# Moving loads, products and row buffers of a selective state-space layer between engines and places in the order

## The chip, the cores and the metric

The kernel runs on all 8 cores of one Trainium2 chip. Each core computes one quarter of the tokens of one of two sequences; the cores exchange nothing. The metric is the device time in microseconds of the slowest core. Besides its own 512 tokens a core must know the state that the earlier tokens leave, so it also computes a part of the work for up to three earlier chunks of 512 tokens.

## The reference

Two layers with residuals, each after a layernorm. The first is a state-space layer with D = 256 channels and N = 16 states:

```python
xc = silu(causal_conv(x, conv_w, 4 taps) + conv_b)
delta = softplus(xc @ Wd.T + bd);  B = xc @ Wb.T;  C = xc @ Wc.T
A = -exp(log_a)
h = exp(A * delta) * h + delta * xc * B      # per token, channel and state
y = sum_n h[n] * C[n]
out = x + (y * sigmoid(x @ Wg.T + bg)) @ Wo.T + bo
```

The second is a mixture of 8 experts of 352 hidden units, two of them chosen for each token, plus a shared expert.

## The kernel before, in words

Channels lie on the 128 partitions in DH = 2 halves; a chunk is CH = 512 tokens. Chunks 0, 1 and 2 are earlier tokens in reversed order, chunk 3 is the core's own. For earlier tokens only the state they leave matters: with R the running sum of delta, that state is, for each n, the sum over tokens of exp(-A R) times u times B[n], where u = delta * xc. For its own tokens the core scans.

The work falls into 64 units, each 1024 columns of work. **Near** units (q 0 to 15) take chunk 0, one for each n. **Far** units (q 16 to 47) take chunks 1 and 2, one for each n and half h. **Own** units (q 48 to 63) take chunk 3, one for each n. A unit has a decay, made by ACT (L921 for far, L925 for near and own), an input u * B[n], and what DVE does with both: a multiplication with a running sum (L1199 near, L1202 far) or a scan (L1217 own). In own units the state is then multiplied with C[n] (POOL L730 for n up to 12, DVE L1231 for the others) and summed by PE (L1571, L1576). `h_first` (L1252) adds near and far sums and starts the own units. After them come the gate, the output projection and the experts.

The input u * B[n] is made in one of three ways, by table. On PE as a product of the transposed u with a diagonal matrix of B[n] (L1537), where the diagonal is made by POOL (L681) or ACT (L901); in the form called scaled, ACT multiplies the transposed u (L899) and PE only transposes. On POOL (L719 far, L722 near and own) or on DVE (L1188 far, L1191 near) it is one multiplication of u with the row B[n], which a DMA on SP's queue has spread over all partitions (L621). Rows lie in the buffers `Bb`; a load waits until the input that used the buffer before is made. Whichever of decay and input PE does not write lies in PSUM, in one of three slots, and the other in a ring of 5 buffers in SBUF.

Chunks 1, 2 and 3 are prepared beside the units: transposition of the normalised tokens ("turn"), convolution ("conv", DVE L1042 and L1045 or PE L1437), silu, projection "z" (PE L1446, L1448), softplus ("soft", ACT L810, L812), "delta" (DVE L1060), "u" (POOL L695), "R" (DVE scan L1076, or L1073 where the chunk is in the table R_Z: it reads z from PSUM in place of a constant in SBUF), "br" (the rows of B and C, PE L1458, copied by ACT L822, stored to DRAM by SP L598) and "bt" and "ut", the transposed B and u (PE L1388, copied by ACT L831, L835 or DVE L1098, L1103). The order is written out by hand: STEPS says for each engine ahead of which unit a step stands. Engines run their own lists and wait on semaphores. "up" and "down" load expert weights through POOL's queue (L691), "tail" loads the weights behind the gate, "c" the rows of C (L629), on SP's queue. JOB_FILL sets filler matmuls (L1591) ahead of a step on PE, place() the PSUM banks of a step's result.

## Time and profile before

| | us |
|---|---|
| median of 3 runs | 220.3 (218.72 to 220.48) |
| the profiled execution | 221.06 |
| its span, slowest core | 219.3 |
| spans of its 8 cores | 214.5 to 219.3 |
| PE, DVE, ACT, POOL busy | 192.0, 176.9, 165.6, 108.1 |

A busy share is an average over stages with different limits, so it is read by stage below. The releaser that a row names in brackets is what ended the engine's idle time before it. Durations of rows overlap a little on ACT and DVE, since a row includes the start and end of an instruction; on PE, records count two passes of each f32 matmul.

### The profile page before, as it was taken

To read this page: it belongs to the slowest core of one execution; us is meant where nothing else is said; L and a number is where in the kernel's file an instruction comes from. 1 tells how busy PE (TensorE), PEld (TensorE's weight loads), DVE (VectorE), ACT (ScalarE), POOL (GpSimd) and SP (SyncE) were. 2 spreads that over 40 slices of the span, in tenths; PEclk is the share of its full clock that TensorE was granted. 3 is DMA by queue.
4 is the path that set the end of the run, shared out by engine and by line. 5 is a ranking of instruction groups with operands and counts; after the bars stand their busy time and mean duration, and the time that the engine had idled before them with its cause. 6 is when DMAs were issued, how large, how long until landed. Compare 5 with 4: busy or idle time off the path is not lost.

```text
span 219.3 us, 3568 instructions; the slowest of 8 cores (214.5 to 219.3 us)
## 1 busy us (share of the span) xinstructions
PE 192.0 (88%) x1159; PEld 139.4 (64%) x1164; DVE 176.9 (81%) x353; ACT 165.6 (75%) x282; POOL 108.1 (49%) x71
## 2 busy tenths in 40 slices
PE   8799769778997998879979997999968869999993
PEld 3442437335953953367679877999956648866672
DVE  3894598996989995869888789999989645478883
ACT  2768889767976989869997599999993045398850
POOL 1222238365852098199999968999980000000000
PEclk9999999957999999999999999999999999999999
DMA  4947312998594534514442760566200000000003
GB/s 137 300 97 100 86 66 101 166 121 145 120 208 86 128 69 140 120 34 88 100 108 76 170 235 21 101 108 115 49 0 0 0 3 0 0 0 3 1 0 96
DMA packets 9586, 19.17 MB, mean 87 GB/s; under 512 B 1248, under 2 KB 3808, under 8 KB 9568
## 3 DMA queue, kind: packets, MB, share of 16 engines
q1 hardware_dynamic: 7696, 15.25, 28.1%
q0 software_dynamic: 1152, 3.15, 10.2%
q10 hardware_dynamic: 720, 0.55, 1.0%
q8 instruction: 9, 0.15, 0.3%
q14 instruction: 9, 0.07, 0.1%
HBM read 21.31 MB, written 0.79 MB: 101 GB/s over the span
## 4 chain that ended last, share of the span: by engine, by line
PE 54%; DVE 14%; issue 10%; POOL 7%; DMA 7%; ACT 5%; DVEq 0%; POOLq 0%; ACTq 0%; SPq 0%
PE banks L1537 18%; PE banks L1448 5%; DMA Bb<-bc_far 5%; PE banks L1680 5%; PE banks L1693 4%; POOL ring L719 4%; PE banks L1571 4%; PE banks L1388 3%; DVE ring L1202 3%; PE banks L1670 3%; PE banks L1458 3%; PE banks L1663 2%; PE banks L1576 2%; DVE bnst L1007 2%; DVE xin L1217 2%
## 5 line engine op out<-in xcount | busy, mean ns | idle before, releaser
L1537 PEld LDWEIGHTS banks<-diag,uT 128*128 128x128 f32 x512 | 60.4, 195 | 10.3 <-DVE ring L1202 7.4
L1537 PE MATMUL banks<-diag,uT 128*128 128x128 f32 x512 | 62.7, 280 | 4.8 <-DVE ring L1202 4.0
L1202 DVE SCALAR_TENSOR_TENSOR ring<-banks,ring 128x1024 f32<-128x1024 f32 x32 | 37.9, 1220 | 8.4 <-POOL ring L719 5.5
L719 POOL TENSOR_TENSOR ring<-u,Bb 128x1024 f32<-128x1024 f32 x14 | 33.0, 2385 | 13.9 <-DMA Bb<-bc_far 13.9
L1217 DVE TENSOR_TENSOR_SCAN xin<-ring,h_first,banks 128x512 f32<-128x512 f32 (+1 forms) x20 | 23.1, 1206 | 0.9 <-ACT ring L925 0.6
L1199 DVE SCALAR_TENSOR_TENSOR ring<-banks,ring 128x512 f32<-128x512 f32 x32 | 20.5, 683 | 1.9 <-PE banks L1537 1.0
L921 ACT ACTIVATE banks<-R,negA 128x1024 f32<-128x1024 f32 x16 | 17.7, 1114 | 4.5 <-DVE ring L1202 3.3
L925 ACT ACTIVATE ring<-delta_own,negA 128x512 f32<-128x512 f32 x28 | 18.7, 726 | 0.0
L1448 PE MATMUL banks<-xc,wf 128*128 128x512 f32 x32 | 17.7, 679 | 0.0
L921 ACT ACTIVATE ring<-R,negA 128x1024 f32<-128x1024 f32 x16 | 17.3, 1138 | 0.0
L695 POOL TENSOR_TENSOR u<-delta,xc 128x512 f32<-128x512 f32 x6 | 7.6, 1271 | 18.6 <-DVE delta L1060 18.6
L681 POOL TENSOR_SCALAR_AFFINE_SELECT diag<-BT 128x1024 f32<-128x1024 f32 (+1 forms) x13 | 12.5, 966 | 8.2 <-ACT BT L831 7.5
L730 POOL TENSOR_TENSOR xn<-xin,xc 128x1024 f32<-128x1024 f32 x6 | 14.2, 2371 | 3.3 <-DVE xin L1217 3.1
L1366 DVE SCALAR_TENSOR_TENSOR u<-banks,share,u 128x256 f32<-128x256 f32 x30 | 13.0, 477 | 3.6 <-PE banks L1693 2.1
L901 ACT ACTIVATE diag<-ident,BT 128x128 f32<-128x128 f32 x48 | 15.2, 395 | 0.0
L978 ACT ACTIVATE xc<-banks 128x1024 bf16<-128x1024 f32 (+1 forms) x16 | 12.1, 806 | 2.2 <-PE banks L1680 2.1
L925 ACT ACTIVATE banks<-R,negA 128x512 f32<-128x512 f32 x18 | 11.6, 677 | 2.1 <-DVE ring L1199 1.3
L1437 PE MATMUL banks<-xpT,gate 128*128 128x512 f32 x24 | 10.9, 598 | 1.7 <-DVE xpT L1085 1.2
L722 POOL TENSOR_TENSOR ring<-u,Bb 128x1024 f32<-128x1024 f32 x5 | 11.8, 2362 | 0.1
L1693 PE MATMUL banks<-wdT,uT 128*128 128x256 bf16 x96 | 11.8, 272 | 0.0
L1591 PE MATMUL banks<-still 128*128 128x512 bf16 x40 | 10.5, 419 | 1.2 <-DVE still L997 1.1
L1680 PE MATMUL banks<-xc,wuT 128*128 128x512 bf16 (+1 forms) x51 | 11.2, 354 | 0.2
...
## 6 DMA issues: line engine op xcount, KB each, us to landing
...
```

Source lines behind the costliest of these rows:

```text
L719: g.tensor_tensor(sum_in_sbuf(q), u[:, h, a:b], row, ALU.mult).then_inc(input_pool, 1)
L730: g.tensor_tensor(weighed(n), state(n), c_row(n).unsqueeze(1).broadcast_to([P, DH, CH]), ALU.mult).then_inc(weighted_p, 1)
L901: last = s.activation(diag[:, d % DIAGS, k * P:(k + 1) * P], ident[:], ACT.Copy, scale=BT[:, a // P + k, n:n + 1])
L921: last = s.activation(dst, R[:, h, a:b], ACT.Exp, scale=negA[:, h, n:n + 1])
L925: last = s.activation(both(dst)[:, i], src, ACT.Exp, scale=negA[:, i, n:n + 1])
L1199: last = v.scalar_tensor_tensor(out=both(drop)[:, i], in0=both(keep)[:, i], scalar=1.0, in1=both(drop)[:, i], op0=ALU.mult, op1=ALU.mult, ...
L1202: last = v.scalar_tensor_tensor(out=drop, in0=keep, scalar=1.0, in1=drop, op0=ALU.mult, op1=ALU.mult, accum_out=acc[:, 1, h, n:n + 1])
L1217: last = v.tensor_tensor_scan(state(n)[:, h, part], both(dec)[:, h, part], both(inp)[:, h, part], first, ALU.mult, ALU.add)
L1448: last = t.matmul(result("z", c, o), WdT[:, h, o * P:(o + 1) * P], xc[:, c, h], start=False, stop=(h == DH - 1))
L1537: last = t.matmul(sum_in_psum(q)[:, col:col + P], uT[:, a // P + k, i * P:(i + 1) * P], diag[:, d % DIAGS, k * P:(k + 1) * P], start=True, ...
L1680: last = t.matmul(up_bank(j)[:, part], wuT[:, e, h, j * P:(j + 1) * P], xb[:, h, part], start=(h == 0), stop=(h == DH - 1))
L1693: last = t.matmul(down_tile(e, k), hq[:, e % 2, j, k * P:(k + 1) * P], wdT[:, e, j, :], start=(j == 0 and k == told[0]), stop=False, skip_ ...
```

## The change

Row buffers grow from 2 to 3: the third lies in `xin`, where normalised chunks have been read. The ring of near and far units gets a sixth buffer (`pb_more`). DVE makes the input of near n = 12 too, which leaves POOL four near inputs. R of chunks 1 and 2, half 0, reads z from PSUM, in place of both halves of chunk 0. For far n = 1 the row is loaded in two halves, and POOL makes the first 512 columns of its two inputs ahead (`make_early`), as soon as the first half is there. Expert loads, C rows and the tail weights stand at other places of their queues; own diagonals of n = 3, 6, 7, 9 and 13 are made by POOL, where ACT made all from 3 on; near n = 10 and own n = 5 are scaled; PE sums states one unit later. Fillers, banks and side steps change places. In the diff, parts of the tables and unchanged context are left out.

```diff
-RING = 5
+RING, RING_OWN = 6, 5
 DIAGS = 3
-ROWS = 2
+ROWS = 3
 C_RING = 8
 H_RING, P_RING = 4, 3
 
 
 PE_INPUT = {'near': (3, 4, 6, 9, 10, 13, 14), 'far': (0, 5, 7, 9, 10, 12, 13, 15), 'own': (2, 3, 4, 5, 6, 7, 8, 9, 10, 11, 12, 13, 14, 15)}
-DVE_INPUT = {'near': (0, 5, 11, 15), 'far': (3,), 'own': ()}
-DIAG_ACT = {'near': (4, 6), 'far': (0,), 'own': (3, 4, 5, 6, 7, 8, 9, 10, 11, 12, 13, 14, 15)}
-SCALED = {'near': (), 'own': (11, 12, 13, 14, 15)}
-ACT_AHEAD = 1
+DVE_INPUT = {'near': (0, 5, 11, 12, 15), 'far': (3,), 'own': ()}
+DIAG_ACT = {'near': (10,), 'far': (0,), 'own': (2, 4, 5, 8, 10, 11, 12, 14, 15)}
+SCALED = {'near': (10,), 'own': (5, 11, 12, 13, 14, 15)}
+ACT_AHEAD = 2
 POOL_C = (0, 1, 2, 3, 4, 5, 6, 7, 8, 9, 10, 11, 12)
 DIAG_AHEAD = 2
-SUM_LAG, WEIGH_LAG, POOL_LAG = 3, 1, 1
+SUM_LAG, WEIGH_LAG, POOL_LAG = 4, 1, 1
 
 START_FILL, OWN_FILL, UNIT_FILL = 18, 8, 0
-JOB_FILL = {('conv', 1, 1): 7}
-INPUT_FILL = {}
+JOB_FILL = {('conv', 1, 1): 9, ('ut', 0, 0): 1, ('bt', 2, 0): 2, ('turn', 3, 0): 3, ('conv', 3, 1): 3, ('bt', 1, 0): 4}
+INPUT_FILL = {48: 5, 49: 2}
 BATCHES = ((0, 0, 4), (1, 0, 1), (1, 1, 4), (2, 0, 4), (3, 0, 4))
 HEAD = 1
 HALVED = 2
 PE_ROWS = ()
+EARLY = (1,)
+WIDE_FROM = 0
+BANK = {('br', 3, 0): 1, ('br', 1, 0): 0, ('ut', 1, 0): 0, ('bt', 2, 0): 0, ('z', 3, 1): 0, ('ut', 2, 0): 0, ('conv', 2, 1): 1, ('z', 0, 0): 0, ('gate', 3, 0): 0, ('ut', 3, 0): 0, ('z', 1, 1): 1, ('z', 1, 0): 0, ('gate', 3, 1): 1, ('turn', 3, 0): 0, ('bt', 3, 0): 0, ('ut', 0, 0): 0}
 NEAR_SINGLE, NEAR_SBUF = 3, 0
-R_Z = ((0, 0), (0, 1))
+R_Z = ((1, 0), (2, 0))
 PE_CONV = ((0, 1), (1, 1), (2, 1), (3, 0), (3, 1))
 
 
...
-        0: [("std", 0, 0), ("norm", 0, 0), ("decays", 0, 0), ("std", 1, 0), ("turn", 0, 0), ("std", 2, 0), ("silu", 0, 0),
-            ("silu", 0, 1), ("bias", 0, 0), ("turn", 1, 0), ("soft", 0, 0), ("std", 3, 0), ("soft", 0, 1), ("norm", 2, 0),
-            ("norm", 2, 1)],
+        0: [("std", 0, 0), ("norm", 0, 0), ("std", 1, 0), ("norm", 1, 0), ("turn", 0, 0), ("bias", 0, 0), ("decays", 0, 0),
+            ("std", 2, 0), ("silu", 0, 0), ("silu", 0, 1), ("std", 3, 0), ("turn", 1, 0), ("soft", 0, 0), ("soft", 0, 1),
+            ("br", 0, 0), ("norm", 2, 0), ("norm", 2, 1), ("bt", 0, 0)],
         1: [("turn", 2, 0)],
-        2: [("silu", 1, 0), ("silu", 1, 1), ("bt", 0, 0)],
-        4: [("soft", 1, 0)],
-        5: [("std", 4, 0)],
+        2: [("silu", 1, 0), ("silu", 1, 1)],
+        4: [("std", 4, 0), ("soft", 1, 0)],
...
-        5: [("R", 1, 0), ("const", 0, 0)],
-        6: [("shift", 4, 0), ("delta", 1, 1)],
-        8: [("R", 1, 1)],
-        9: [("bt", 1, 0)],
+        0: [("stats", 0, 0), ("shift", 0, 0), ("stats", 1, 0), ("bias", 0, 0), ("norm", 0, 1), ("shift", 1, 0),
+            ("stats", 2, 0), ("head", 1, 0), ("conv", 0, 0), ("shift", 2, 0), ("norm", 1, 1), ("stats", 3, 0),
+            ("shift", 3, 0), ("delta", 0, 0), ("delta", 0, 1), ("R", 0, 0), ("R", 0, 1), ("halo", 3, 0), ("conv", 1, 0)],
+        1: [("ut", 0, 0), ("stats", 4, 0)],
+        2: [("conv", 2, 0)],
+        3: [("delta", 1, 0)],
+        5: [("R", 1, 0)],
+        6: [("delta", 1, 1)],
+        7: [("const", 0, 0), ("R", 1, 1), ("ut", 1, 0)],
+        8: [("shift", 4, 0)],
         11: [("delta", 2, 0)],
-        12: [("delta", 2, 1)],
-        14: [("R", 2, 0), ("norm", 3, 0), ("R", 2, 1), ("ut", 2, 0)],
+        12: [("delta", 2, 1), ("R", 2, 0)],
+        14: [("R", 2, 1), ("ut", 2, 0)],
         15: [("turn", 3, 0)],
...
     "pool": {
-        0: [("up", 0, 0), ("down", 0, 0), ("u", 0, 0)],
-        1: [("u", 0, 1)],
-        3: [("up", 0, 1), ("down", 0, 1), ("u", 1, 0)],
-        7: [("up", 0, 2), ("down", 0, 2)],
-        8: [("u", 1, 1)],
-        13: [("up", 0, 3), ("down", 0, 3), ("u", 2, 0)],
-        15: [("u", 2, 1)],
-        35: [("u", 3, 0)],
-        45: [("u", 3, 1)],
+        0: [("down", 0, 0), ("u", 0, 0), ("u", 0, 1)],
+        6: [("down", 0, 1)],
+        7: [("u", 1, 0), ("up", 0, 0), ("up", 0, 1)],
+        11: [("u", 1, 1)],
+        13: [("up", 0, 2), ("down", 0, 2), ("u", 2, 0), ("down", 0, 3)],
+        15: [("u", 2, 1), ("early", 1, 0), ("early", 1, 1)],
+        33: [("u", 3, 0)],
+        35: [("u", 3, 1)],
+        37: [("up", 0, 3)],
     },
     "sp": {
         0: [("store", 0)],
-        7: [("store", 1), ("tail", 0), ("tail", 1), ("store", 2)],
+        7: [("store", 1), ("store", 2), ("early", 1)],
         15: [("store", 3)],
-        16: [("c", 0), ("c", 1), ("c", 2), ("c", 3), ("c", 4), ("c", 5), ("c", 6), ("c", 7), ("c", 8), ("c", 9), ("c", 10),
-            ("c", 11), ("c", 12), ("c", 13), ("c", 14), ("c", 15)],
+        16: [("c", 1), ("tail", 0), ("c", 6), ("c", 0), ("c", 2), ("c", 4), ("c", 7), ("c", 3), ("c", 9), ("c", 8),
+            ("c", 5), ("c", 11), ("c", 10), ("c", 14), ("c", 15), ("tail", 1), ("c", 12), ("c", 13)],
...
+        slot_at = []
+        for q in range(len(units)):
+            free = range(3 if WIDE_FROM <= q < FIRST_OWN + LAST_WIDE else 2)
+            slot_at.append(min(free, key=lambda i: max([p for p, j in enumerate(slot_at) if j == i], default=i - 3)))
+
         def slot_of(q):
-            return q % 3 if q < FIRST_OWN + LAST_WIDE else q % 2
+            return slot_at[q]
 
...
+        ring_at = []
+        for q, unit in enumerate(units):
+            free = range(RING_OWN if unit[0] == "own" else RING)
+            ring_at.append(min(free, key=lambda i: max([p for p, j in enumerate(ring_at) if j == i], default=i - RING)))
+
         def sum_in_sbuf(q):
-            return ring[:, q % RING]
+            i = ring_at[q]
+            return ring[:, i] if i < 5 else (more_c if i == 6 else pb_more)[:].rearrange("p i t -> p (i t)")
+
+        def ring_free(eng, q):
+
+            before = [i for i in range(q) if ring_at[i] == ring_at[q]]
+            if before:
+                eng.wait_ge(used, before[-1] + 1)
+
+        def last_in_ring(i):
+            return max([q for q in range(len(units)) if ring_at[q] == i], default=-1)
 
...
+        def parts_of(g):
+
+            return 2 if loads[g][0] == "far" and loads[g][1] in EARLY else 1
+
+        def row_there(eng, group, half=False):
             i, k = load_of(group)
-            eng.wait_ge(row_loaded[row_buffer[i]], 16 * (len(loads_before(i)) + 1))
+            eng.wait_ge(*((early_loaded[group[1]], 16) if half else (row_loaded[row_buffer[i]], 16 * (len(loads_before(i)) + 1))))
 
...
+            if (step, c, h) in BANK:
+                a = BANK[step, c, h]
+                b = a + (2 if step in ("turn", "ut") else 1)
+            elif step == "row" and c == 0:
                 a, b = 3, 4
...
-            def load_row(g):
+            def load_row(g, early=False):
                 part, n, count = loads[g]
                 a, b = span(part)
+                cols = slice(0, count * (b - a))
+                if parts_of(g) == 2:
+                    cols = slice(0, CH) if early else slice(CH, FAR)
                 if part == "near" and n < NEAR_SBUF:
                     sp.wait_ge(br_copied[0], 1)
                 else:
-                    for c in chunks(part):
+                    for c in chunks(part)[:1 if early else None]:
                         sp.wait_ge(bc_stored[c], 16)
-                if loads_before(g):
+                if loads_before(g) and (early or parts_of(g) == 1):
                     before, first, rows_before = loads[loads_before(g)[-1]]
                     for k in range(first, first + rows_before):
                         sp.wait_ge(*input_of(last_unit((before, k))))
+                        if before == "far" and k in EARLY:
+                            sp.wait_ge(input_early, DH * (EARLY.index(k) + 1))
                 if part == "near" and n < NEAR_SBUF:
                     src = bcT[n:n + 1, 0, :].unsqueeze(1).broadcast_to([1, P, CH])
                 elif count == 1:
-                    src = bc_rows[part][n:n + 1, :]
+                    src = bc_rows[part][n:n + 1, cols]
                 else:
                     src = bc_rows[part][n:n + 2, :].rearrange("(o r) t -> o (r t)", o=1)
-                if row_buffer[g] >= 2 and not loads_before(g):
+                if row_buffer[g] >= 2 and not loads_before(g) and (early or parts_of(g) == 1):
                     for j in range(2):
                         sp.wait_ge(normed[row_buffer[g] - 1][j], len(tiles_in(row_buffer[g] - 1, j)[0]))
-                sp.dma_start(rows_in(row_buffer[g])[:, 0:count * (b - a)], src if part == "near" and n < NEAR_SBUF else src.partition_broadcast(P)).then_inc(row_loaded[row_buffer[g]], 16)
+                sp.dma_start(rows_in(row_buffer[g])[:, cols], src if part == "near" and n < NEAR_SBUF else src.partition_broadcast(P)).then_inc(early_loaded[n] if early else row_loaded[row_buffer[g]], 16)
 
             def load_c(n):
                 sp.wait_ge(bc_stored[OWN], 16)
@@ -626,6 +663,8 @@
                     sp.wait_ge(u_made[n // DH], DH)
                 if n >= C_RING:
                     sp.wait_ge(*weighted(n - C_RING))
+                elif n >= OWN * DH:
+                    sp.wait_ge(used, last_in_ring(6) + 1)
                 sp.dma_start(c_row(n), bc_own[N + n:N + n + 1, :].partition_broadcast(P)).then_inc(c_loaded[n % C_RING], 16)
 
...
+            def make_early(n, h):
+
+                q = units.index(("far", n, h))
+                pool.wait_ge(u_made[1], DH)
+                row_there(pool, ("far", n), True)
+                ring_free(pool, q)
+                g.tensor_tensor(sum_in_sbuf(q)[:, 0:CH], u[:, h, CH:2 * CH], row_of(("far", n))[:, 0:CH], ALU.mult).then_inc(input_early, 1)
+
             def make_input(q):
                 part, n, h = units[q]
                 a, b = span(part)
                 for c in chunks(part):
                     pool.wait_ge(u_made[c], DH)
                 row_there(pool, (part, n))
-                if q >= RING:
-                    pool.wait_ge(used, q - RING + 1)
+                if part == "far" and n in EARLY:
+                    g.tensor_tensor(sum_in_sbuf(q)[:, CH:], u[:, h, 2 * CH:PRE], row_of((part, n))[:, CH:], ALU.mult).then_inc(input_pool, 1)
+                    return
+                ring_free(pool, q)
...
+                if units[q][0] == "far" and units[q][1] in EARLY:
+                    dve.wait_ge(input_early, DH * EARLY.index(units[q][1]) + units[q][2] + 1)
 
...
```

In the order in which POOL (GpSimd) issues its work, this is the place from the first u of chunk 0 to the u of chunk 1 before; u is delta times xc, `diag` the diagonals of B, `ring` a unit's input, `wuT` and `wdT` the expert weights:

```order
L691 DMA wuT<-w_up 128x1536
L691 DMA wdT<-w_down 128x1536
L695 TENSOR_TENSOR u<-delta,xc 128x512 x2
L681 AFFINE_SELECT diag<-BT 128x512
L722 TENSOR_TENSOR ring<-u,Bb 128x1024 x2
L691 DMA wuT<-w_up 128x1536
L691 DMA wdT<-w_down 128x1536
L695 TENSOR_TENSOR u<-delta,xc 128x512
L691 DMA wuT<-w_up 128x1536
L691 DMA wdT<-w_down 128x1536
```

The same place in the changed kernel:

```order
L732 DMA wdT<-w_down 128x1536
L736 TENSOR_TENSOR u<-delta,xc 128x512 x2
L722 AFFINE_SELECT diag<-BT 128x512
L773 TENSOR_TENSOR ring<-u,Bb 128x1024
L722 AFFINE_SELECT diag<-BT 128x512
L773 TENSOR_TENSOR ring<-u,xin 128x1024
L722 AFFINE_SELECT diag<-BT 128x512
L732 DMA wdT<-w_down 128x1536
L736 TENSOR_TENSOR u<-delta,xc 128x512
L732 DMA wuT<-w_up 128x1536 x2
```

One expert load in place of two stands ahead of u of chunk 0, one in place of two ahead of u of chunk 1, and diagonals stand between the two inputs, the second of which reads a row in the third buffer (`xin`).

On SP's queue, the rows of B for far units before, from the second store of chunk rows on:

```order
L598 DMA bc_far<-bcT 32x512
L621 DMA Bb<-bc_far 128x1024 x8
L598 DMA bc_own<-bcT 32x512
L621 DMA Bb<-bc_own 128x1024
L629 DMA xc<-bc_own 128x512 x6
```

and in the changed kernel:

```order
L630 DMA bc_far<-bcT 32x512 x2
L658 DMA Bb<-bc_far 128x512 x2
L658 DMA xin<-bc_far 128x1024
L658 DMA Bb<-bc_far 128x1024 x2
L658 DMA xin<-bc_far 128x1024
L658 DMA Bb<-bc_far 128x1024 x2
L658 DMA xin<-bc_far 128x1024
L630 DMA bc_own<-bcT 32x512
L658 DMA Bb<-bc_own 128x1024
```

The first far row comes in two halves of 512 columns, and every third row goes to `xin`.

POOL in the own units of the changed kernel, from its second product with C on (before, the 13 products stand there with nothing between them):

```order
L781 TENSOR_TENSOR pb_more<-xin,xc 128x1024
L722 AFFINE_SELECT diag<-BT 128x512
L781 TENSOR_TENSOR xn<-spl,xc 128x1024
L722 AFFINE_SELECT diag<-BT 128x512
L781 TENSOR_TENSOR xn<-xin,xc 128x1024
L781 TENSOR_TENSOR pb_more<-xin,xc 128x1024
L722 AFFINE_SELECT diag<-BT 128x512
L781 TENSOR_TENSOR xn<-xin,more_c 128x1024
```

Three of the four diagonals that now stand between products are seen here; the fourth stands ahead of the product of n = 10.

## Rows read from the trace of the kernel before

**Rows 1.** The head of the page.
```profile
span 219.3 us, 3568 instructions; the slowest of 8 cores (214.5 to 219.3 us)
```

**Rows 2.** Windows of core 0: stretch, length, busy us, granted clock, DMA share, GB/s.
```profile
29.30:77.80 48.50, 41.24 (x222) 27.79 (x221) 44.54 (x99) 39.50 (x70) 25.40 (x21) 0.93 0.66 131
77.80:129.80 52.00, 46.57 (x285) 33.64 (x284) 42.02 (x71) 44.57 (x48) 46.36 (x26) 1.00 0.46 115
129.80:168.00 38.20, 34.26 (x297) 32.72 (x296) 37.24 (x35) 36.66 (x84) 30.58 (x13) 1.00 0.32 59
```
The busy columns are PE, PE's weight loads, DVE, ACT and POOL; a count of instructions follows each.

**Rows 3.** The same of core 2, far stage.
```profile
77.20:125.80 48.60, 45.91 (x287) 33.64 (x285) 41.94 (x71) 44.34 (x48) 45.94 (x25) 1.00 0.41 121
```

**Rows 4.** The chain that ended last, around the first far rows: start, length, what.
```profile
71.09 5.08 DMA Bb<-bc_far
...
85.82 5.93 DMA Bb<-bc_far
```

**Rows 5.** Waits from 77 to 130 us: engine, line, waited for, us in total.
```profile
POOL ring L719 <- DMA Bb<-bc_far: 13.9, 2, 8.4
```

**Rows 6.** Timeline of POOL: start, length, instruction, idle before it and releaser.
```profile
31.00 0.64 POOL L681 TENSOR_SCALAR_AFFINE_SELECT diag<-BT 128x512 f32<-128x512 f32 x1 [7.53 <-ACT BT L831]
...
45.16 2.35 POOL L722 TENSOR_TENSOR ring<-u,Bb 128x1024 f32<-128x1024 f32 x1
...
85.66 1.12 POOL L681 TENSOR_SCALAR_AFFINE_SELECT diag<-BT 128x1024 f32<-128x1024 f32 x1
92.33 4.69 POOL L719 TENSOR_TENSOR ring<-u,Bb 128x1024 f32<-128x1024 f32 x2 [5.55 <-DMA Bb<-bc_far]
...
149.05 2.38 POOL L730 TENSOR_TENSOR xn<-spl,more_c 128x1024 f32<-128x1024 f32 x1
...
161.26 2.36 POOL L730 TENSOR_TENSOR xn<-xin,xc 128x1024 f32<-128x1024 f32 x1
```

**Rows 7.** Timeline of DVE.
```profile
34.06 0.69 DVE L1199 SCALAR_TENSOR_TENSOR ring<-banks,ring 128x512 f32<-128x512 f32 x1 [0.86 <-POOL ring L722]
...
45.56 3.03 DVE L1076 TENSOR_TENSOR_SCAN R<-one,R,delta 128x512 f32<-128x512 f32 x1
...
50.79 0.69 DVE L1060 SCALAR_TENSOR_TENSOR delta<-spl,banks 128x512 f32<-128x512 f32 x1 [0.85 <-ACT spl L812]
...
69.01 1.28 DVE L1076 TENSOR_TENSOR_SCAN R<-one,R,delta 128x512 f32<-128x512 f32 x1
70.21 0.71 DVE L1024 TENSOR_SCALAR xn<-xin,rstd,shift 128x256 f32<-128x256 f32 x2
...
72.03 1.20 DVE L1103 COPY uT<-banks 128x1024 f32<-128x1024 f32 x1
...
86.17 1.69 DVE L1188 TENSOR_TENSOR ring<-u,Bb 128x1024 f32<-128x1024 f32 x1 [1.41 <-DMA Bb<-bc_far]
```

**Rows 8.** Timeline of PE.
```profile
45.68 3.78 PE L1448 MATMUL banks<-xc,wf 128*128 128x512 f32 x4
...
60.42 1.98 PE L1448 MATMUL banks<-xc,wf 128*128 128x512 f32 x4
...
164.79 1.04 PE L1571 MATMUL banks<-ident,xn 128*128 128x128 f32 x8
...
168.02 1.99 PE L1576 MATMUL banks<-xn,ident 128*128 128x256 f32 x8 [0.36 <-DVE xn L1231]
```

**Rows 9.** By line: L1217, the own scans, and its waits; L1191, DVE's near inputs.
```profile
L1217 DVE TENSOR_TENSOR_SCAN xin<-ring,h_first,banks x20: 722/1254/1281, 134.7 to 164.8; 128x512 f32<-128x512 f32 x18, 128x256 f32<-128x256 f32 x2
...
  ACT ring L925: 0.6, 2
...
L1191 DVE TENSOR_TENSOR ring<-u,Bb x4: 1210/1256/2360, 29.3 to 73.1; 128x1024 f32<-128x1024 f32 x4
```

**Rows 10.** Lines L629 (C rows) and L647 (tail weights): us from issue to landing.
```profile
DMA to landing us min/median/max: 4.8/6.3/9.8
...
DMA to landing us min/median/max: 4.6/6.1/7.6
```

More of the change, by code:

```diff
@@ L62 @@
     "pe": {
-        0: [("fill", 0, 2), ("fill", 0, 7), ("turn", 0, 0), ("head", 1, 0), ("conv", 0, 1), ("bias", 0, 0), ("turn", 1, 0),
+        0: [("fill", 0, 2), ("fill", 0, 7), ("turn", 0, 0), ("bias", 0, 0), ("head", 1, 0), ("conv", 0, 1), ("turn", 1, 0),
             ("z", 0, 0)],
@@ L73 @@
         14: [("br", 2, 0), ("bt", 2, 0), ("ut", 2, 0)],
-        16: [("turn", 3, 0)],
+        15: [("turn", 3, 0)],
         18: [("conv", 3, 0)],
         19: [("conv", 3, 1)],
-        24: [("gate", 3, 0)],
+        25: [("gate", 3, 0)],
         26: [("gate", 3, 1), ("z", 3, 0)],
@@ L105 @@
+        38: [("br", 3, 0)],
+        42: [("sigm", 3, 0), ("bt", 3, 0)],
+        47: [("ut", 3, 0)],
     },
     "dve": {
-        0: [("stats", 0, 0), ("shift", 0, 0), ("norm", 0, 1), ("stats", 1, 0), ("bias", 0, 0), ("shift", 1, 0),
-            ("norm", 1, 0), ("stats", 2, 0), ("head", 1, 0), ("shift", 2, 0), ("conv", 0, 0), ("norm", 1, 1),
-            ("stats", 3, 0), ("delta", 0, 0), ("shift", 3, 0), ("R", 0, 0), ("delta", 0, 1), ("br", 0, 0), ("R", 0, 1),
-            ("conv", 1, 0)],
@@ L656, in side @@
                         load_c(i)
+                    if step == "early":
+                        load_row(loads.index(("far", i, 1)), True)
             for g in range(len(loads)):
@@ L1635, in _ @@
                 sum_state(n)
+            if not turned_back:
+                for j in range(2):
+                    turn_states(j)
             for n in range(N - HALVED, N):
```

44 lines of the change are left out of this document (20 added, 24 removed).

## The prediction

> **What bounds the kernel now.** I read these views in this order. The head of the page first [rows 1]: the profiled execution took 221.06 us, its slowest core spans 219.3 us and the quickest 214.5 us, so 1.76 us lie outside the span. Then the windows by stage of core 0 [rows 2]: the front ends at 29.3 us, the near units take 48.5 us, the far units 52.0 us, the own units and the first half of the gate 38.2 us, and what is left (51.3 us) is the output projection and the experts, which the diff does not touch. The reader should see that no engine is full in the far stage (PE 46.6, POOL 46.4, ACT 44.6, DVE 42.0 of 52.0), so something is waited for. Core 2 does the same far work in 48.6 us [rows 3]. So 3.4 of the 4.8 us between the two cores arise in the far stage.
>
> The chain of waits names it [rows 4]: the row of B for the first far units is asked for at 71.09 us, after its store, and lands 5.08 us later; the next row that matters is asked for at 85.82 us, when POOL has finished with a buffer, and lands after 5.93 us. The waits of the far stage [rows 5] put 13.9 us of POOL on such rows in two waits. POOL starts again at 92.33 us after 5.55 us of idleness [rows 6]. DVE shows the other waits [rows 7].
>
> **Far stage, what goes.** With two buffers, the fourth row can be asked for only when the first is read, though POOL and DVE by then need it. With three, rows of n=1, 2 and 3 are outstanding together, and row 4 goes out when n=1 is used (in the time of before at about 81 us instead of 85.8) and needs 5 to 6 us [rows 4], so it is there near 87 us, when POOL ends the diagonal that follows n=2 (85.66 + 1.1, rows 6). The 5.55 us of POOL and the 1.41 us of DVE ahead of its input of n=3 [rows 7] should go. The early half takes two products of 512 columns ahead of the full row: half of POOL's two inputs of 2.36 us each, so 2.4 us, move into the 8 us in which POOL waits for the row. What of this reaches the end? After the waits, the stage is held by the work itself: PE has 46.6 us in it, some of it the fillers ahead of the own units, and gets 3 new filler matmuls ahead of ("conv", 3, 1), under 1 us. Core 2, whose POOL waited little, needs 48.6 us with PE busy for 45.9 [rows 3]. So the bounds are 0 (core 0 stays at 52.0: rows late for another reason) and -5.4 us (52.0 - 46.6, no idle slice of PE left); I take 47.5 us, a little under core 2 because its own POOL still waited: -4.5 us. One expert load moves into this stage (unit 37), 0.6 us of POOL, and u of the own chunk is made at units 33 and 35 instead of 35 and 45. The cover of both is POOL's gain of 2.4 us; without it they would cost 0.6 us.
>
> **Near stage, what goes and comes.** DVE is busy for 44.5 of 48.5 us [rows 2], so it is the engine that counts. Gone: R of chunk 1, half 0, took 3.03 us where the same scan takes 1.28 us at 69.01 [rows 7]. It began at 45.56, while POOL's product ran from 45.16 for 2.35 us [rows 6], and ended at 48.59, one scan's length after that product: it was held for 1.75 us. DVE's near inputs take 1.21 us at least and 1.26 at the median, and one of the four 2.36 us [rows 9], in the same way. The form with z takes one operand from PSUM, as do the scans of the own stage, which run beside a full POOL at 1.25 us at the median [rows 9]; so -1.75. The Trainium skill, "SBUF — State Buffer", section "Who interferes with whom", says that a VectorE instruction with two SBUF inputs and a GpSimd instruction that reads SBUF exclude each other for a whole instruction. The trace agrees, with 3.03 against 1.28 us. That rule speaks against the fifth input on DVE, since this instruction has both operands in SBUF: by it each of the five could lose up to one POOL product, and the sum would be 2.4 us higher for the one that is added. One of the four was held, by 1.15 us, so I cost the new one at 1.21 + 1.15 / 4 = 1.5 us. DVE also gets the copy of uT of chunk 1 (1.20 us) and gives up two normalisations (0.71 us at 70.21, rows 7) and a small BT copy, which I leave out. Waits of DVE that the order should shorten: 0.86 us at 34.06, where POOL's product was late, and 0.85 us at 50.79 [rows 7]. The first came from POOL's 7.53 us of waiting for BT [rows 6], whose copy ACT made only at its unit 2; it is now in unit 0, ahead of the first decay, and one expert load instead of two stands between the near inputs and u of chunk 1. The second follows a projection that PE ran in 3.78 us against 1.98 us for the same at 60.42 [rows 8], as the granted clock stood at 0.93 over the stage: two more fillers stand ahead, but the wait of PE for ACT behind them stays, so I count half. In sum: -1.75 - 0.86 - 0.4 - 0.7 + 1.5 + 1.2 = -1.0 us. Ends: +4.1 (1.2 and 1.2 added, a hold of 2.36, less the 0.7 given up, nothing regained) and -5.2 (1.75 + 0.7 + all 4.0 us in which DVE idles + the 1.15 us of that held input, less 2.4 added). As POOL gives up one product of 2.36 us and does u of chunk 1 earlier, I take a value on the better side of that sum: -2.2 us.
>
> **Own stage.** It is balanced: DVE 37.2, ACT 36.7, PE 34.3, POOL 30.6 of 38.2 us [rows 2], and POOL's 13 products run back to back from 132.6 to 163.62 [rows 6]. Four diagonals leave ACT for POOL: 4 x 0.64 = 2.6 us among those products. POOL's last one then ends 2.6 us later; PE took its sum only at 164.79, and waited 0.36 us ahead of 168.02 [rows 8], a slack of 1.5 us, so +1.1 us. ACT loses about as much as it was late: DVE waited for it for 0.6 us in two waits [rows 9]: -0.6. Net +0.5 us; ends -0.6 and +2.6. SUM_LAG 4 moves a sum one unit back on PE and is costed at nothing: the sum is covered by the inputs of later n; without them a sum's 1.04 us [rows 8] would come late.
>
> Front: bias, normalisations and copies change places on ACT and DVE, and nothing is added; 0, bounded by one copy of 1.20 us [rows 7] either way. The two tail loads leave the near stage for the own stage: costed at nothing while their 7.6 us [rows 10] lie ahead of the projection at 172 us.
>
> **Sum.** 219.3 - 4.5 - 2.2 + 0.5 = 213.1 us of span, + 1.76 = 214.9 us. The median shown (220.3) is 0.8 us under the profiled execution; the forecast has few waits for rows left in it, so I do not lower it by that. It is 2.5% below the median.
>
> **Rivals.** A, larger: POOL is no longer late for anything in the near stage, the 4.0 us of idle DVE go too: near -5.2 instead of -2.2, so 211.9 us. For it: POOL has 23 us idle there [rows 2]. Against: DVE's idle times have several releasers (PE, ACT, POOL).
>
> B, no change: rows do not set the end. Core 2 begins far at 77.2 us, core 0 at 77.8, and needs 48.6; if PE's slots rather than rows hold it there (52.0 to 48.6 = -3.4), the near stage pays +0.8 for DVE's new work, and the own stage +1.5 because its selects are hidden no further than the slack, it is 219.3 - 1.1 + 1.76 = 220.0 us. For it: PE has only 2.7 us idle on core 2 in far. That the third buffer does not do what it says would end here too: far n=3 shares its buffer with near 15, whose product is the last of the near stage, so its request goes out at about 74 and not at 71 us; it is needed at 86, so this costs nothing if it lands within 12 us.
>
> C, slower: the rows of C for n=12 and 13 stand in SP's order behind that of n=15, which waits for product 7, and behind the 776 KB of the tail. Product 7 ended at 151.43 [rows 6]; three selects later it is 153.3, and with three requests of about 0.35 us 154.5. Row 12 lands between 4.8 and 9.8 us later [rows 10] if the transfers run side by side, and up to 7.6 + 9.8 = 17.4 us later if in turn: 159.3 to 171.9. Product 12 is due at 161.26 + 2.6 = 163.9. So it loses 0 to 8.0 us, and 214.9 + 8.0 = 222.9 us. It decides from a delay of 7.6 us on. For it: everything behind (copy of y, turn, projection) waits for product 12. Against: 16 rows of 256 KB land in 6.3 us at the median.
>
> **Numbers.** A measurement of this kernel tells 1% from no change, so faster is under 218.1 and slower over 222.5 us. Forecast 0.56, A 0.16, B 0.16, C 0.12. C is slower in two thirds of its cases (0.08) and else within 1% (0.04); B is within 1% but for 0.02. So faster 0.74, same 0.18, slower 0.08. The range takes in A's time and most of B: 210.8 to 219.6 us; outside lie C, the far end of B, and a little under A.
>
> **What would show it.** In the changed profile: DVE's first reduction of 1024 columns at about 75.6 us and h_first at about 123 us on every core; no wait of POOL for bc_far over 1 us after the first; R of chunk 1, half 0, at 1.27 us; POOL's products in own ending 2.6 us later after h_first than now; the cores within 2 us of each other. Wrong would be the near stage if DVE shows products or scans of 2.3 us or more, the far stage if POOL still waits for a row after n=2, and the own stage if POOL waits for xc<-bc_own at n=12.

## The result and the profile after

The changed kernel takes 224.83 us at the median (223.44 to 226.02), the kernel before 219.51 us beside it: a ratio of 1.0245, with an interval of 1.0141 to 1.0348. It is slower, where the forecast was 214.9 us; whether by more than 2% the interval does not settle. Some executions of each of these kernels have the cores of one die at a lower granted clock and take longer: the ratios leave them out, the medians do not. The profiled execution took 223.44 us; its slowest core is core 6, with a span of 221.7 us. The head of the page [rows 1], and the row of section 2 that gives the granted clock of TensorE in 40 slices, of before and then of after:

```profile
span 221.7 us, 3569 instructions; the slowest of 8 cores (218.3 to 221.7 us)
```

```profile
PEclk9999999957999999999999999999999999999999
```

```profile
PEclk9999796589999999999999999999999999999999
```

One slice is 5.5 us. Before, the clock fell once, from 44 to 55 us; now it falls from 22 to 28 us, and again from 33 to 50 us, to 0.5 in the lowest slice. Windows of core 6 of after, cut where DVE's near input, its first far reduction and h_first stand [rows 2, 3]:

```profile
35.00:83.00 48.00, 41.52 (x216) 27.41 (x219) 42.83 (x97) 38.88 (x67) 19.51 (x19) 0.89 0.63 115
83.00:132.60 49.60, 46.86 (x290) 34.51 (x291) 43.89 (x70) 46.08 (x52) 47.20 (x27) 1.00 0.47 115
132.60:174.70 42.10, 38.60 (x315) 35.92 (x313) 39.51 (x38) 31.05 (x64) 32.91 (x18) 1.00 0.43 82
```

The stages between four events in DVE's timeline (first near reduction, first far reduction, h_first, end of span), in us. The slowest core of before is core 0, that of after core 6:

| | to first near | near | far | h_first to the end | span |
|---|---|---|---|---|---|
| before, core 0 | 30.61 | 47.24 | 51.93 | 89.5 | 219.3 |
| after, core 6 | 36.78 | 46.18 | 49.67 | 89.1 | 221.7 |
| difference | +6.2 | -1.1 | -2.3 | -0.4 | +2.4 |
| forecast | 0 | -2.2 | -4.5 | +0.5 | -6.2 |
| after, core 0 | 35.51 | 45.47 | 49.69 | 88.7 | 219.4 |

The forecast cut its stages at DVE's first near input, 1.3 us ahead of the first near reduction before; by that cut the front lost 5.7 us and the near stage gained 0.6.

The loss arises before the near stage. On the 8 cores the first near reduction starts at 34.6 to 37.7 us instead of 30.6 to 32.5. The timeline of DVE of before shows the place (line numbers are those of each kernel: L1045 and L1097 are the same convolution of chunk 1, half 0, in three instructions):

```profile
22.69 1.26 DVE L1073 TENSOR_TENSOR_SCAN R<-delta,R,banks 128x512 f32<-128x512 f32 x1
26.46 0.55 DVE L1042 TENSOR_SCALAR u_own<-xpT,small_s 128x512 f32<-128x512 f32 x1 [2.51 <-ACT xpT L794]
27.04 2.33 DVE L1045 SCALAR_TENSOR_TENSOR u_own<-xpT,small_s,u_own 128x512 f32<-128x512 f32 x3
29.28 1.22 DVE L1191 TENSOR_TENSOR ring<-u,Bb 128x1024 f32<-128x1024 f32 x1
```

DVE of after, core 6:

```profile
22.08 3.42 DVE L1128 TENSOR_TENSOR_SCAN R<-one,R,delta 128x512 f32<-128x512 f32 x2
25.43 0.67 DVE L1104 COPY xoT<-xpT 128x2 f32<-128x2 f32 x3
28.01 0.55 DVE L1094 TENSOR_SCALAR u_own<-xpT,small_s 128x512 f32<-128x512 f32 x1 [1.92 <-ACT xpT L847]
28.59 6.50 DVE L1097 SCALAR_TENSOR_TENSOR u_own<-xpT,small_s,u_own 128x512 f32<-128x512 f32 x3
35.02 1.65 DVE L1244 TENSOR_TENSOR ring<-u,Bb 128x1024 f32<-128x1024 f32 x1
```

POOL of after, core 6, in the same time:

```profile
22.24 2.18 POOL L736 TENSOR_TENSOR u<-delta,xc 128x512 f32<-128x512 f32 x1 [0.96 <-DVE delta L1112]
24.88 1.05 POOL L722 TENSOR_SCALAR_AFFINE_SELECT diag<-BT 128x512 f32<-128x512 f32 x1 [0.46 <-ACT BT L884]
28.31 2.45 POOL L773 TENSOR_TENSOR ring<-u,Bb 128x1024 f32<-128x1024 f32 x1 [2.38 <-DMA Bb<-bc_near]
30.72 1.09 POOL L722 TENSOR_SCALAR_AFFINE_SELECT diag<-BT 128x512 f32<-128x512 f32 x1
31.78 2.77 POOL L773 TENSOR_TENSOR ring<-u,xin 128x1024 f32<-128x1024 f32 x1
```

POOL no longer idles for BT until 31.00 us [rows 6]. Its row lands at 28.3 us, and from then on it works without a pause; the convolution, whose operands `xpT` and `u_own` both lie in SBUF, takes 6.50 us for 2.33 (on the other cores 4.29 to 4.58). POOL suffers as well: a select of 512 columns takes 1.05 us where it took 0.64 [rows 6], and the second u 2.18 where it took 1.27. What waits behind the convolution, on ACT and then on PE:

```profile
35.13 0.63 ACT L856 ACTIVATE xc<-u_own 128x512 f32<-128x512 f32 x1 [4.64 <-DVE u_own L1097]
```

```profile
36.48 0.58 PE L1644 MATMUL banks<-still 128*128 128x512 bf16 x1 [4.26 <-ACT xc L853]
36.86 1.91 PE L1441 MATMUL banks<-ident,u 128*128 128x128 f32 x8
```

PE had no work for 4.26 us, and its next instructions ran at the 1.2 GHz level: 1.91 us for eight transposes that take 1.04 at the full clock (an equal set of eight stands in [rows 8]). So the slow clock carries part of the delay on (the fall from 22 to 28 us does not: core 0 of after is without it, and on every core the convolution's products begin 7.1 us after the second delta of chunk 0): windows of core 6 of after, with a granted clock of 0.50 and 0.75 after the idle time:

```profile
28.00:36.00 8.00, 4.22 (x11) 1.65 (x9) 7.88 (x5) 3.35 (x5) 7.69 (x5) 0.93 0.02 6
36.00:41.00 5.00, 3.20 (x11) 2.20 (x12) 4.17 (x10) 4.18 (x6) 0.14 (x1) 0.50 0.64 120
41.00:50.00 9.00, 9.00 (x40) 6.07 (x40) 8.89 (x25) 5.97 (x10) 2.44 (x4) 0.75 0.46 126
```

It ends in a wait of DVE for spl, where before there were 0.85 us [rows 7]. R of the same chunk, which took 3.03 us, is now unheld, as forecast:

```profile
51.05 1.27 DVE L1125 TENSOR_TENSOR_SCAN R<-delta,R,banks 128x512 f32<-128x512 f32 x1
...
57.32 0.69 DVE L1112 SCALAR_TENSOR_TENSOR delta<-spl,banks 128x512 f32<-128x512 f32 x1 [3.80 <-ACT spl L865]
```

In the far stage POOL's second row wait [rows 5, 6] is gone. DVE's two inputs of n=3 and POOL beside them, core 6 of after (DVE's first took 1.69 before [rows 7], its second 1.21):

```profile
88.68 1.86 DVE L1241 TENSOR_TENSOR ring<-u,Bb 128x1024 f32<-128x1024 f32 x1
...
91.61 3.29 DVE L1241 TENSOR_TENSOR pb_more<-u,Bb 128x1024 f32<-128x1024 f32 x1
```

```profile
89.40 2.09 POOL L722 TENSOR_SCALAR_AFFINE_SELECT diag<-BT 128x1024 f32<-128x1024 f32 x1
91.46 5.66 POOL L770 TENSOR_TENSOR ring<-u,Bb 128x1024 f32<-128x1024 f32 x2
...
113.22 1.27 POOL L736 TENSOR_TENSOR u_own<-delta_own,xc 128x512 f32<-128x512 f32 x1 [2.39 <-DVE delta_own L1112]
```

The last row is a new wait: u of the own chunk, half 1, stands ten units earlier on POOL, and DVE's delta, on which it rests, six units later.

### The profile page after: what moved, and what is told of

Same layout as the page of the kernel before. It is cut to its first block, busy times and chain, and to the rows that moved or that the text cites. A ratio compares the mean times of both kernels' runs of the same rounds, so it can differ in the third digit from the quotient of the medians.

```text
span 221.7 us, 3569 instructions; the slowest of 8 cores (218.3 to 221.7 us)
## 1 busy us (share of the span) xinstructions
PE 196.9 (89%) x1163; PEld 140.9 (64%) x1171; DVE 181.4 (82%) x350; ACT 162.4 (73%) x266; POOL 113.4 (51%) x77
## 4 chain that ended last, share of the span: by engine, by line
PE 70%; DVE 15%; ACT 7%; issue 6%; DVEq 0%; ACTq 0%
PE banks L1590 21%; PE banks L1490 6%; PE banks L1501 6%; PE banks L1441 5%; PE banks L1624 5%; PE banks L1736 5%; PE banks L1644 4%; PE banks L1749 4%; DVE u_own L1097 3%; PE banks L1726 3%; PE banks L1719 2%; PE banks L1629 2%; DVE xin L1270 2%; PE banks L1678 2%; PE banks L1511 2%
## 5 line engine op out<-in xcount | busy, mean ns | idle before, releaser
L1590 PEld LDWEIGHTS banks<-diag,uT 128*128 128x128 f32 x496 | 58.2, 194 | 10.1 <-DVE ring L1255 3.2
L1590 PE MATMUL banks<-diag,uT 128*128 128x128 f32 x496 | 60.5, 279 | 4.2 <-DVE ring L1255 1.8
L1255 DVE SCALAR_TENSOR_TENSOR ring<-banks,ring 128x1024 f32<-128x1024 f32 x26 | 31.1, 1221 | 5.1 <-PE banks L1590 3.2
L1644 PE MATMUL banks<-still 128*128 128x512 bf16 x52 | 16.0, 456 | 5.8 <-ACT xc L853 4.3
L722 POOL TENSOR_SCALAR_AFFINE_SELECT diag<-BT 128x512 f32<-128x512 f32 (+1 forms) x18 | 16.9, 940 | 3.0 <-PE banks L1590 2.5
L1252 DVE SCALAR_TENSOR_TENSOR ring<-banks,ring 128x512 f32<-128x512 f32 x28 | 17.9, 682 | 0.3 <-ACT ring L977 0.2
L1644 PEld LDWEIGHTS banks<-still 128*128 128x128 bf16 x57 | 6.2, 114 | 14.9 <-issue 9.8
L770 POOL TENSOR_TENSOR ring<-u,Bb 128x1024 f32<-128x1024 f32 x6 | 15.1, 2527 | 0.0
L973 ACT ACTIVATE ring<-R,negA 128x1024 f32<-128x1024 f32 x12 | 13.3, 1138 | 0.0
L770 POOL TENSOR_TENSOR ring<-u,xin 128x1024 f32<-128x1024 f32 x5 | 11.8, 2370 | 0.0
```

The costliest lines, as they stand in the source:

```text
L770: g.tensor_tensor(sum_in_sbuf(q), u[:, h, a:b], row, ALU.mult).then_inc(input_pool, 1)
L973: last = s.activation(dst, R[:, h, a:b], ACT.Exp, scale=negA[:, h, n:n + 1])
L1252: last = v.scalar_tensor_tensor(out=both(drop)[:, i], in0=both(keep)[:, i], scalar=1.0, in1=both(drop)[:, i], op0=ALU.mult, op1=ALU.mult, ...
L1255: last = v.scalar_tensor_tensor(out=drop, in0=keep, scalar=1.0, in1=drop, op0=ALU.mult, op1=ALU.mult, accum_out=acc[:, 1, h, n:n + 1])
L1590: last = t.matmul(sum_in_psum(q)[:, col:col + P], uT[:, a // P + k, i * P:(i + 1) * P], diag[:, d % DIAGS, k * P:(k + 1) * P], start=True, ...
L1644: t.matmul(bank, still[:], still[:, 0:1].broadcast_to([P, CH]), start=start, stop=start, skip_group_check=True)
```

## The experiments

The theory H: a DVE instruction with both operands in SBUF and a POOL instruction that reads SBUF hold each other up, and the change has moved POOL's near product onto DVE's convolution. The Trainium skill, "SBUF — State Buffer", section "Who interferes with whom", states the exclusion, for a whole instruction. The trace of the change agrees: in core 6's chain of waits the three products of the convolution take 2.73, 1.01 and 2.72 us, where three took 2.33 us before, and each ends 0.6 us after the POOL instruction beside it (30.76, 31.81 and 34.55 us). The rivals of H are the form of R, the clock by itself, the place of the expert loads, and the third row buffer.

**First group: one part back, or one part alone.** `a_btlate`: the change, with ACT's copy of BT of chunk 0 at unit 2, where it was before.

```diff
-            ("br", 0, 0), ("norm", 2, 0), ("norm", 2, 1), ("bt", 0, 0)],
+            ("br", 0, 0), ("norm", 2, 0), ("norm", 2, 1)],
-        2: [("silu", 1, 0), ("silu", 1, 1)],
+        2: [("silu", 1, 0), ("silu", 1, 1), ("bt", 0, 0)],
```

> The changed kernel with one step back: ACT copies BT of chunk 0 at its unit 2, behind the silus of chunk 1. Theory H (held instructions): in the changed kernel POOL's first selects and near products fall on DVE's convolution of chunk 1, half 0, whose three steps with both operands in SBUF took 4.3 to 6.5 us instead of 2.33, and on DVE's first near input (1.65 to 3.37 instead of 1.22). With the copy late they take 2.3 and 1.2 us again, the first near reduction comes at 31 to 32 us instead of 36.8, and the run is 4 to 5 us shorter: 219.5 to 221. Rival C (clock and the later z of chunk 1): the near units are long because PE's granted clock fell and DVE waited 3.8 us for spl; then less than 1.5 us comes back: over 223.

Measured: 219.3 us, ratio to before 0.9991 (0.9944 to 1.0039). The convolution takes 2.33 us, the first near reduction begins at 32.4 to 33.9 us. Moving one copy of 0.24 us gives back 5.5 us, and the far stage stays at 49.7 to 50.0 us.

`b_btearly`: the kernel before, with that copy at unit 0.

> The kernel before with one step of the change: ACT copies BT of chunk 0 in its unit 0, behind the normalisation of chunk 2, and no longer at unit 2. Theory H: the same convolution steps of DVE are held by POOL, first reduction 3 to 5 us later than the kernel before, run at 222.5 to 224.5. Rival C: nothing of the clock or of z is changed, and POOL's first products come earlier, so 219.5 or a little under.

Measured: 219.27 and 220.31 us, two executions and no ratio. A loss of the size that I expected did not come, though so few executions would not show a small one. The first near reduction begins at 33.4 to 34.2 us on the 8 cores, about 2 us later than before, and the stages behind it make that up. The trace of core 7 shows what is held. DVE, then POOL:

```profile
28.46 2.32 DVE L1045 SCALAR_TENSOR_TENSOR u_own<-xpT,small_s,u_own 128x512 f32<-128x512 f32 x3
30.70 3.37 DVE L1191 TENSOR_TENSOR ring<-u,Bb 128x1024 f32<-128x1024 f32 x1
```

```profile
30.58 2.41 POOL L722 TENSOR_TENSOR ring<-u,Bb 128x1024 f32<-128x1024 f32 x1 [4.85 <-DMA Bb<-bc_near]
```

The row lands at 30.58 us, when the convolution is nearly over, and only the near input behind it is held. So the copy alone does not make the loss: it takes away a cover, and a second thing decides whether the convolution has ended when the row lands.

`a_poolwait`: the change, and POOL waits ahead of its first near product until the convolution is made. POOL needs nothing that the convolution makes; the wait only parts the two.

```diff
+                if q == 1:
+                    pool.wait_ge(conv_step.sem, conv_step.after(by_dve.index((1, 0))))
                 ring_free(pool, q)
```

> The changed kernel with one wait added: POOL starts its first near product only when DVE has done the last step of the convolution of chunk 1, half 0. BT is copied early as in the changed kernel. Theory H: the steps take 2.33 us, or a little more if a select ahead of the product meets them; DVE's first near input can still meet POOL's product (1.2 to 3.4 us). 2 to 4.5 us come back: 220.5 to 223. Rival C: the wait makes POOL later and nothing else, so 225 or more.

Measured: 219.14 us, ratio 0.9994 (0.9949 to 1.0039). POOL, core 2, with the wait, and the clock row of its page:

```profile
32.36 3.17 POOL L775 TENSOR_TENSOR ring<-u,Bb 128x1024 f32<-128x1024 f32 x1 [5.17 <-DVE u_own L1099]
```

```profile
PEclk9999999999999999999999999999999999999998
```

POOL now idles 5.17 us there, where the same core of the change idled 2.97 us for its row, and the kernel is some 5.5 us faster (ratios of 0.9994 and 1.0245), more than I expected of H. The convolution takes 2.33 us, DVE's near input 1.22, and the near stage 43.2 us on cores 0 and 2, 4.1 under core 0 of before. This is the most direct evidence for H, since no step is moved. It also shows that the clock's fall behind PE's idle time came of the holds. Other falls do not: with the convolution unheld, core 1 here has a granted clock of 0.77 from 22 to 28 us, and core 0 of `pw_rz` one of 0.70 from 33 to 38 us.

`b_rows3`: the kernel before, with ROWS = 3 alone.

> The kernel before with ROWS = 3 and nothing else. If the far stage was held by rows on the slowest core only, its 5.5 us wait of POOL for bc_far goes and the far stages of all cores come to 47.5 to 48.6 us: 1 to 3 us shorter, 216.5 to 218.5. If PE and the order of DVE hold that stage, as its 49.7 us in the changed kernel say, under 0.7 us is gained: 219 to 219.5.

Measured: 219.93 us, ratio 1.0027 (0.9997 to 1.0057). POOL's row waits after the first are gone, yet the far stage takes 49.6 to 52.5 us: core 0 gains 1.4 us, and core 2 loses 3.9 against the 48.6 it had [rows 3]. On every core DVE's inputs of n=3 are held, 2.14 and 3.30 us on core 2 instead of 1.82 and 1.21; POOL waits 2.9 us for DVE's reductions there, a wait that core 2 did not have. The time is a little above both ranges that I gave.

**Second group: what else sets the collision, and what holds the far stage.** `a_upback`: the change, with the first expert load again at POOL's start.

```diff
-        0: [("down", 0, 0), ("u", 0, 0), ("u", 0, 1)],
+        0: [("up", 0, 0), ("down", 0, 0), ("u", 0, 0), ("u", 0, 1)],
-        7: [("u", 1, 0), ("up", 0, 0), ("up", 0, 1)],
+        7: [("u", 1, 0), ("up", 0, 1)],
```

> The change, with one edit: GpSimd issues the first expert load again at its very start, as the kernel before did. Theory H (GpSimd's near product falls on VectorE's convolution of chunk 1 because the first broadcast row lands early, at 28.3 us): with one load ahead of it in the queues the row lands later, some 1.5 to 2.5 us, the product of near n=1 begins near 30 us, the convolution takes 2.33 us or at most 3.4 us instead of 4.3 to 6.5, and VectorE's near input is the one that is held (3.4 us instead of 1.2 to 1.65). First near reduction about 34 to 35.5 us on the slowest core instead of 36.8, time 220.5 to 223 us, below the change's 224.8. Rival L (the load's place acts on nothing but the traffic): convolution as in the change, time 224 to 226 us.

Measured: 224.04 us, ratio 1.021 (1.014 to 1.0281). A miss: the convolution takes 4.29 to 6.50 us as in the change, and POOL's product begins at 30.49 us on core 6 and 31.16 on core 0, while the convolution begins at 29.3 to 29.9. The load's place is not what decides: counted from the second delta of chunk 0, POOL's product began only 0.3 us later on the mean of the cores.

`a_rz`: the change, with R of chunk 0 from z again.

```diff
-R_Z = ((1, 0), (2, 0))
+R_Z = ((0, 0), (0, 1), (1, 0), (2, 0))
```

> The change, with R of both halves of chunk 0 reading z from PSUM again, as in the kernel before. Theory H: the two scans take 1.27 us each instead of 1.71 us, so VectorE comes to the convolution up to 0.9 us sooner; how much of a GpSimd instruction each of its three steps then meets is another draw between 2.33 and 6.5 us, so the time is 222 to 225.5 us, and the convolution's length and not R's tells it: if it stays at 4.3 to 6.5 us on most cores, the time is above 222. Rival R (the form of R is what the loss comes from): the loss goes with it, time 219 to 220.5 us although the convolution stays long.

Measured: 221.8 us, ratio 1.0066 (1.003 to 1.0103). The time lies just under what H allowed, and not in the way it expected: the convolution is unheld on all 8 cores. DVE, then POOL, of core 6:

```profile
22.68 2.44 DVE L1125 TENSOR_TENSOR_SCAN R<-delta,R,banks 128x512 f32<-128x512 f32 x2
...
28.36 2.32 DVE L1097 SCALAR_TENSOR_TENSOR u_own<-xpT,small_s,u_own 128x512 f32<-128x512 f32 x3
30.61 1.22 DVE L1244 TENSOR_TENSOR ring<-u,Bb 128x1024 f32<-128x1024 f32 x1
```

```profile
31.44 2.60 POOL L773 TENSOR_TENSOR ring<-u,Bb 128x1024 f32<-128x1024 f32 x1 [5.33 <-DMA Bb<-bc_near]
```

The two scans take 2.44 us instead of 3.42, POOL's u beside the second 1.27 instead of 2.18. From the second delta to the convolution's first product pass 6.3 us instead of 7.1 (21.47 to 28.59 in the change, 22.07 to 28.36 here). The held scans act through ACT: its first decay waits 0.73 us for R in the change, and the copy of `xpT` that the convolution needs stands behind that decay. So the form of R is a part of the second thing: it was itself held, and it pushed the convolution into the time after the row.

It is not all of it. The convolution's products begin 5.6 us after the second delta in the kernel before, 6.3 here and 7.1 in the change. The 0.7 us between the first two stands beside one more move of the change, which no run takes back alone: ACT copies the rows of B and C (0.68 us) ahead of its first decay, where DVE did it before. And POOL's row came later here than in the change, 8.0 to 9.4 us after that delta instead of 6.8 to 8.3 (on core 6 9.4 instead of 6.8). Where POOL's product began up to 1.5 us behind the convolution's products (the change and `a_upback`, 16 cores), they were held; where it began 1.6 us behind or more (`b_btearly` and here, 16 cores), they were not, and here it was 1.8 to 3.1 us. How much of that is the form of R and how much the row is not separated. On cores 0, 1 and 5 the near input is still held (3.38 us), and the slowest core, core 5, is one of these.

`pw_far`: `a_poolwait`, and POOL waits ahead of far n=4 for DVE's inputs of n=3.

```diff
+                if (part, n, h) == ("far", 4, 0):
+                    pool.wait_ge(*input_of(units.index(("far", 3, 1))))
                 while made < len(pool_groups) and first_unit(pool_groups[made]) <= q + DIAG_AHEAD:
```

> The change, with the wait of GpSimd for the convolution of chunk 1 (that kernel measured 219.14 us), and one more: ahead of its work on far n=4 GpSimd waits until VectorE has made both far inputs of n=3. Theory P (in the far stage GpSimd and VectorE lose to each other's port, and holds of VectorE's n=3 inputs eat what the third row buffer gives): the input of half 1 takes 1.2 us instead of 3.3, that of half 0 1.2 to 2.2, GpSimd idles 1 to 2.5 us once, and the far stage (first far reduction to the far stage's end) goes from 49.9 to 47.9 to 49.0 us; time 217.3 to 218.7 us. Rival G (GpSimd's own work is the bound of the far stage, so its idle time costs what VectorE's held time gives back): the far stage stays 49.5 to 50.5 us, time 218.8 to 220 us, with VectorE's waits for GpSimd's ring longer by what the holds lose.

Measured: 219.74 us, ratio 1.0008 (0.9971 to 1.0046). DVE's second input takes 1.22 us on every core, and the far stage is 50.3 us on cores 0 and 4 and up to 51.8, not shorter than 49.7 to 50.8. The waits of core 4 in the far stage, POOL's and DVE's:

```profile
POOL diag L722 <- DVE pb_more L1245: 3.5, 1, 3.5
POOL u_own L736 <- DVE delta_own L1116: 2.1, 1, 2.1
```

```profile
DVE ring L1259 <- POOL ring L772: 4.2, 4, 1.3
```

POOL idles 3.5 us for DVE's inputs and 2.1 for delta_own, and what DVE's inputs save comes back as waits for POOL: rival G. The wait that parts the two pays only where POOL has time to give.

`pw_rz`: `a_poolwait` and the R_Z of `a_rz`.

> The change, with the wait of GpSimd for the convolution of chunk 1, and R of chunk 0 from PSUM. Against the kernel with the wait alone (219.14 us) VectorE saves up to 0.9 us ahead of its convolution of chunk 1. Theory H: with the convolution unheld (2.33 us) the first near reduction comes 0 to 0.9 us sooner (32.2 to 33.1 us) and the time is 218.0 to 219.3 us. Rival Z (z of chunk 0 out of TensorE comes later than R's place, so R waits for it): a wait for TensorE of 0.5 to 1.5 us ahead of R, and a time of 219.3 to 220.5 us.

Measured: 218.49 us, ratio 0.9952 (0.9916 to 0.9988). The first near reduction begins at 31.7 to 32.2 us.

**Third group.** `pw_rz_u`: `pw_rz`, with POOL's u of the own chunk, half 1, at unit 41.

```diff
-        35: [("u", 3, 1)],
         37: [("up", 0, 3)],
+        41: [("u", 3, 1)],
```

> The kernel with GpSimd's wait for the convolution of chunk 1 and R of chunk 0 from PSUM (218.49 us), with one more edit: GpSimd's second u of the own chunk stands at unit 41 instead of 35. There GpSimd waits 2.1 to 3.2 us for VectorE's delta of that half, with VectorE short of its far products afterwards (two waits of 0.7 and 1.1 us). Theory G (GpSimd's work bounds the far stage, so that any idle time of it there is paid): the wait goes to under 0.5 us, VectorE's waits for the ring at the stage's end go, and the far stage falls from 49.7 to 48.3 to 49.0 us; time 217.2 to 218.0 us. Rival D (VectorE bounds it: reductions, held inputs and the pace of TensorE's slots): the far stage stays within 0.3 us of 49.7, VectorE waits for TensorE or ScalarE instead, time 218.2 to 219 us.

Measured: 217.62 us, ratio 0.9944 (0.9916 to 0.9972). The wait is gone, and the far stage is 49.0 us on every core. The waits of DVE on core 0, where POOL no longer stands among the releasers:

```profile
DVE ring L1257 <- PE banks L1592: 3.6, 6, 0.8
DVE pb_more L1257 <- PE banks L1592: 1.1, 2, 0.6
```

This kernel is 0.6% faster than the kernel before and some 3% faster than the change. Against `pw_rz` the intervals of the two ratios overlap; the stage shows the gain, 49.0 us for 49.7 to 50.9.

`pw_rows2`: `a_poolwait` with ROWS = 2.

> The change, with GpSimd's wait for the convolution of chunk 1 (219.14 us with three row buffers), and two row buffers instead of three. Theory G: the third buffer does take a row wait of GpSimd out of the far stage, but the wait was 2 us on most cores and 5.5 only on two, and the products that now follow at once hold VectorE's two n=3 inputs (5.4 us for two instead of 2.9): with two buffers GpSimd waits 2 to 5.5 us for its second row, VectorE's inputs take 2.4 to 3.1 us together, and the far stage is 48.5 to 51.5 us with the cores apart; time 218.5 to 220.5 us. Rival B (the buffer is worth what GpSimd's wait was): far stage 52 to 54 us on every core, time 221.5 to 223.5 us.

Measured: 220.84 us, ratio 1.0049 (1.0016 to 1.0082), between the ranges of the two theories. On cores 0 to 3 the far stages take 49.9 to 52.4 us, nearer to theory G, and DVE's inputs of n=3 1.23 to 1.85 and 1.22 us. By the ratios (1.0049 and 0.9994) the third buffer is worth some 1.2 us in the new order, with intervals that overlap, so the size is not settled; in the old order it showed no gain (`b_rows3`).

## Why the prediction was wrong

**The front, costed at nothing.** This is the step that failed: +6.2 us on the slowest core. Its bound of 1.20 us counted copies that change places, not which instruction of POOL would then stand beside which of DVE. The early BT copy took away the cover, and a convolution that begins up to 1.5 us later, 0.8 of it by R of chunk 0 with both operands in SBUF, then met POOL's product. Taking back the copy frees the convolution, and so does parting the engines by a wait; with R from z it was free too, though the row also came later in that run.

This step is some 5.5 of the 9.9 us by which the forecast was off: `a_poolwait`, without the hold, still takes 219.1 us and not 214.9. The rest lies in the far stage and in what the sum started from. Its 219.3 us are core 0 of an execution that took 221.06 us, 1.5 above the median of before, and the far stage of 51.9 us there was shared by core 1 alone; the other six took 48.5 to 49.3. A gain priced on the slowest core ends at the next slowest, unless that core gains too.

**The near stage, -2.2 us; it was -1.1.** Unheld R of chunk 1, half 0, came as costed, and the fifth input was not held (1.22 us). The 0.86 us of POOL's lateness was booked as a gain from the early BT copy, and that copy is what opened the loss: POOL's 7.53 us of waiting [rows 6] was DVE's cover. The half of the clock's share went the other way, with a wait of 3.80 us for spl. Where the convolution is unheld (`a_poolwait`), the stage is 43.1 to 43.7 us, 4.1 less than before on core 0 and 1.9 to 3.0 less on the others. As it begins 0.2 to 2.5 us later, it ends at 75.9 to 76.6 us instead of 77.2 to 78.0.

**The far stage, -4.5 us; it was -2.3.** The row waits went, and all cores became equal (49.7 us on each, against 48.5 to 51.9), both as forecast. The term was mis-sized: its floor was PE's 46.6 us, and POOL was left out of it, though it was busy for 45.94 of 48.60 us on core 2 [rows 3]. On core 6 of after POOL is busy for 47.20 of 49.60 us, and 47.5 us for the whole stage would have left it nothing to wait for. The held inputs of n=3, 5.15 us instead of 2.90, look like the missing 2.25 us, but `pw_far` freed them and the stage did not shorten, since POOL then idled. And 2.39 us of a new wait of POOL for delta_own came of its u at unit 35, which I had costed at its length only; without it the stage is 0.7 us shorter.

**The own stage, +0.5; it was -0.4 for all behind h_first.** POOL's last product begins 33.2 us after h_first, where it was 31.5 (161.26 [rows 6] less 129.78), so it is 1.7 us later and not 2.6, and the slack covered it. Rival C did not come: POOL has no wait for a row of C. Rival B names a time near that of several experiments, and its first half holds in the old order: `b_rows3` takes the row waits away and gains nothing. That PE's slots hold the stage is neither shown nor excluded; POOL's work is what `pw_far` and `pw_rz_u` point to.

**The rule and the trace.** The prediction weighed the exclusion of the two engines for the one DVE instruction that was added, and not for the others. It acted on those, whose neighbours on POOL the change had exchanged: three of a convolution (2.33 to 6.50 us), two scans (2.44 to 3.42), two far inputs. The sign that I named for a wrong near stage, products of 2.3 us or more, appeared at its very start: DVE's first near input took 3.36 to 3.37 us on four cores.

**What stays open.** Why the row for n=1 lands between 28.3 and 31.5 us from core to core and run to run was not tested, nor what ACT's copy of the rows of B and C costs where it now stands. Nor was a far stage under 48.5 us reached; DVE's waits for PE (3.6 and 1.1 us in `pw_rz_u`) are the next to look at.
